# Attention and feed-forward block on eight cores: the weight quarters, the weight requests and the first attention step in another order

**Profile.** The page is one execution under the profiler, slowest core; times in us unless marked ns, Lnnn a source line. Parts: engine busy times, 40 slices in busy tenths (PEclk is TensorE's granted clock), DMA queues, the critical chain, the costliest instruction groups (busy, mean ns, idle before and its releaser), DMA issues. The chain is left out here.

```text
span 369.5 us, 6313 instructions; the slowest of 8 cores (361.0 to 369.5 us)
## 1 busy us (share of the span) xinstructions
PE 316.9 (86%) x2270; PEld 220.1 (60%) x2270; DVE 285.1 (77%) x537; ACT 221.8 (60%) x353; POOL 183.1 (50%) x242
## 2 busy tenths in 40 slices
PE   0599999799999998999999986598888856898975
PEld 0356687577777777778777642166665644665432
DVE  0879987178647589699998968989999968965873
ACT  1664547525666464564555402579999778876841
POOL 2664774345644344565554310368777387642300
PEclk9999999989999999999999999679999999999999
DMA  6989803035434471226256859248799995100001
GB/s 131 322 287 272 271 3 115 1 114 186 120 131 128 177 239 36 84 83 216 71 197 207 310 142 300 71 106 210 268 211 270 291 281 197 57 4 0 2 1 57
DMA packets 19507, 56.94 MB, mean 154 GB/s; under 512 B 2578, under 2 KB 3346, under 8 KB 18452
## 3 DMA queue, kind: packets, MB, share of 16 engines
q1 hardware_dynamic: 19184, 56.01, 49.9%
q10 hardware_dynamic: 292, 0.53, 0.6%
HBM read 55.88 MB, written 0.66 MB: 153 GB/s over the span
## 5 line engine op out<-in xcount | busy, mean ns | idle before, releaser
L937 POOL TENSOR_TENSOR f_ffn_low<-f_ffn,f_w_high 128x512 fp32r<-128x512 f32 x32 | 48.5, 1516 | 66.1 <-ACT f_w_high L1112 66.1
L431 DVE CUSTOM_DVE_ANT_0 d_scores<-d_ps,key_scales_bcast 128x1024 f32<-128x1024 f32 x64 | 75.9, 1219 | 6.8 <-ACT d_steps L367 2.8
L367 ACT ACTIVATE d_steps<-d_scores,d_bias,query_scales 128x2048 uint16<-128x2048 f32 x32 | 67.6, 2114 | 9.3 <-POOL d_bias L321 9.2
L585 PE MATMUL d_ps<-key_stepsT,query_stepsT 128*128 128x512 bf16 x128 | 40.5, 403 | 14.2 <-DVE d_max L431 13.5
L605 PE MATMUL d_pp<-identb,d_steps 128*128 128x128 bf16 x512 | 35.8, 222 | 6.6 <-DVE d_stepsT L455 4.0
L605 PEld LDWEIGHTS d_pp<-identb,d_steps 128*128 128x128 bf16 x512 | 30.0, 99 | 9.3 <-DVE d_stepsT L455 5.2
L937 POOL TENSOR_TENSOR f_ctx_split_v<-ctxT,f_ctx_split_v 128x512 fp32r<-128x512 f32 x16 | 22.5, 1412 | 18.9 <-ACT f_ctx_split_v L1112 18.9
L615 PEld LDWEIGHTS d_po<-value_steps,d_stepsT 128*128 128x128 f16 x512 | 20.6, 96 | 14.0 <-DVE d_stepsT L455 2.9
L360 ACT COPY d_stepsT<-d_pp 128x512 uint32<-128x512 uint32 x41 | 23.3, 595 | 8.9 <-PE d_pp L605 8.9
L1252 ACT ACTIVATE f_gelu<-f_ph,f_bias 128x256 f32<-128x256 f32 x16 | 7.6, 473 | 33.8 <-PE f_ph L1651 33.8
L320 POOL TENSOR_SCALAR d_minus_largest<-d_max,d_minus_sq 128x1 f32<-128x1 f32 x32 | 11.9, 373 | 29.7 <-DVE d_max L431 28.2
(11 more groups left out here) (298 smaller groups left out, 814.2 us busy)
## 6 DMA issues: line engine op xcount, KB each, us to landing
key_scales_bcast<-s_sk_early SPq DMA_DIRECT2D x16, 768.0 KB, 9.7
f_ffn<-in_ffn SPq DMA_DIRECT2D x16, 640.0 KB, 5.6
values_and_weights<-in_w1T SPq DMA_DIRECT2D x8, 512.0 KB, 6.6
values_and_weights<-in_w2T SPq DMA_DIRECT2D x8, 512.0 KB, 6.8
key_scales_bcast<-s_sk_late SPq DMA_DIRECT2D x16, 256.0 KB, 9.1
weight_blocks<-in_w2T SPq DMA_DIRECT2D x4, 1024.0 KB, 15.4
ctxT<-in_ctxT SPq DMA_DIRECT2D x3, 1024.0 KB, 13.8
ctxT<-in_w1T SPq DMA_DIRECT2D x2, 1024.0 KB, 7.6
```

The lines of the kernel that those rows point to most:

```text
L367: act.activation(PI[:, j, :], S[:, j, :], ACT.Exp, bias=nb[:, w, j:j + 1], scale=c["sq"][:, w % QT, HG * (w // QT) + j:HG * (w // QT) + j ...
L431: dve.tensor_tensor_reduce(S[:, j, h * HALF:(h + 1) * HALF], PS[:, u % 2, :], SK[:, SLOT_OF[head % RING], h * HALF:(h + 1) * HALF], 1.0, - ...
L585: last = pe.matmul(PS[:, h, q * 512:(q + 1) * 512], Q[:, w % QT, w // QT, j, :], K[:, w // QT, at:at + 512], start=True, stop=True)
L937: return eng.tensor_tensor(out.bitcast(F32R), x, y, ALU.subtract)
```

**Old kernel.**

| what | value |
|---|---|
| time, median of 3 runs | 386.12 us (372.19 to 389.32) |
| profiled execution, its own time | 371.2 us |
| its span, slowest core | 369.5 us (cores 361.0 to 369.5) |
| busy share of the span: TensorE, VectorE, ScalarE, GpSimd | 86%, 77%, 60%, 50% |
| mean granted TensorE clock, slowest core | 0.982 |
| bytes moved, mean rate | 56.94 MB, 154 GB/s |

**Computes.**

```python
x = x + _L0_xattn_ref(_layernorm(x), ctx_2048)      # per-expert product, 8-bit rounding
x = x + _L0_ffn_ref(_layernorm(x), ...)             # GELU feed-forward with adapters
x = x + _L1_xattn_ref(_layernorm(x), ctx_2048, ...) # attention of 16 heads, below
x = x + _L1_ffn_ref(_layernorm(x), ...)             # ternary-weight feed-forward, below

# _L1_xattn_ref, all 2048 tokens attend to all 2048 keys, head size 32
q = _fq_sym(q * scale, axis=-1); k = _fq_sym(k, axis=-1); v = _fq_sym(v, axis=2)
attn = softmax(einsum('bhqd,bhkd->bhqk', q, k))
attn = _fq_unsigned(attn, axis=-1)                  # rounded to 255 levels
out = einsum('bhqk,bhkd->bhqd', attn, v) @ Wp + bp

# _L1_ffn_ref, weights rounded to -1, 0, 1 before they are used
h = square(relu(_bitlinear(x, w1, g1)))             # d_model 512, d_ff 2048
out = _bitlinear(h, w2, g2)
```

**Change tried.**

- GpSimd rounds two weight quarters as soon as the third layer normalisation of both tiles is done, and one more before the first bias; then one quarter a head (two at head 1 of step 0), and none in step 7. Before, it was none for the first two heads and two for head 3 of steps 1 to 3.
- The projection weight is requested ahead of the key scales of heads 5 to 8, and weight blocks 5 and 6 ahead of the key scales of heads 9 to 12. Block 7 follows them.
- ScalarE zeroes the query buffer, with an activation of scale 0 over 128x2048 values; before, GpSimd did it with a memset.
- In step 0 ScalarE computes the first three exponentials without a copy between them and catches up with seven copies later; TensorE has two filler products after each of the first six halves, and transposes the first three halves earlier.

```diff
+    CATCH_UP = {(0, 3): (0, 1, 2), (1, 0): (3, 4, 5), (1, 1): (6,)}
     STEP = float(2 ** 24)
-    TERNARY = ((0, 0, 1, 1),) + 3 * ((1, 1, 1, 2),) + 3 * ((1, 1, 1, 1),) + ((1, 1, 1, 0),)
+    ROUNDED_EARLY, TERNARY = (2, 1), ((1, 2, 1, 1),) + 6 * ((1, 1, 1, 1),) + ((0, 0, 0, 0),)
...
+            sp.dma_start(c["wp"][:, :, :], a["Wp"].rearrange("(k p) n -> p k n", p=P)).then_inc(wp_in, 16)
             load_keys(5, 6, 7, 8)
-            sp.dma_start(c["wp"][:, :, :], a["Wp"].rearrange("(k p) n -> p k n", p=P)).then_inc(wp_in, 16)
-            load_keys(9, 10, 11, 12)
             load_w(5)
             load_w(6)
+            load_keys(9, 10, 11, 12)
             load_w(7)
             load_keys(13, 14, 15)
...
             blocks_left = [(n, i) for n in range(2 * NB) for i in range(HG)]
+            for _ in range(ROUNDED_EARLY[0]):
+                ternary(*blocks_left.pop(0))
             pool.wait_ge(nsq_s, 1)
+            for _ in range(ROUNDED_EARLY[1]):
+                ternary(*blocks_left.pop(0))
...
                     if (w, j) == (0, 0):
                         beside()
+                    if w == 0 and j < HG - 1:
+                        continue
+                    if (w, j) in CATCH_UP:
+                        for u in CATCH_UP[w, j]:
+                            copy_out(0, u)
+                    if w == 0 or (w, j) == (1, 0):
+                        continue
                     before = w - 1 if j == 0 else w
                     for u in on_act(before):
-                        if (u // 2 + 1) % HG == j and before >= 0:
+                        if (u // 2 + 1) % HG == j:
                             copy_out(before, u)
...
             for u in range(U):
                 scores(0, u)
                 beside(u)
+                if u < U - 2:
+                    keep_busy(pe, c, PP[2], 2)
+                if u == U - 2:
+                    transposes(0, 0)
+            transposes(0, 1)
             for u in range(2):
                 scores(1, u)
+            transposes(0, 2)
             for w in range(NW - 1):
                 for j in range(HG):
-                    transposes(w, 2 * j)
-                    transposes(w, 2 * j + 1)
+                    for u in (2 * j, 2 * j + 1):
+                        if (w, u) > (0, 2):
+                            transposes(w, u)
...
-                pool.wait_ge(vr_s, len(CHUNKS_OF_V))
-                pool.memset(qz.bitcast(F32), 0.0).then_inc(qz_s, 1)
                 for n in range(2 * QT, 3 * QT):
                     power(n)
+                pool.wait_ge(z_s, 3 * QT)
                 on_gpsimd(pool)
...
                 act.copy(SKT[0:H * TL, 0, :], KTR[0:H * TL, 0:P]).then_inc(of_act_s, 1)
+                act.wait_ge(vr_s, len(CHUNKS_OF_V))
+                act.activation(blocks(qz.bitcast(F32), P), c["ones"][:, :].unsqueeze(1).to_broadcast([P, 16, P]), ACT.Copy, scale=0.0).then_inc(qz_s, 1)
```

**Estimate beforehand.** VectorE was taken to set the pace, about 11.2 us per attention step, with gains only where it idles: 371.2 - 5.0 - 2.3 = 363.9 us, plus 0.6 us allowed, 364.5 us; range 360.5 to 369.0 in 8 of 10 cases.

**After the run.** The edit saved 0.8% of the run time.

The changed kernel takes 369.2 us where the kernel before took 372.2 us: 0.992 of its time, 95% interval 0.9892 to 0.9949. That is a real gain, but 3 us and not the nearly 7 us forecast, and the time lies just above the range. The forecast started from a profiled execution of 371.2 us; set beside that one, the profiled execution after the change is 2.0 us shorter. The medians of all executions (369.32 and 379.15 us) include some in which one die ran at a lower clock; the ratio leaves them out.

A forecast was written before the change was run, and what follows sets the result against it.

The forecast's parts named there:

- steps 5 and 6: Attention steps where VectorE lost 2.4 us to a late exponential and 2.5 us to key scales; all 5.0 us taken off.
- the first steps: Attention steps 0 and 1: fillers and earlier transposes keep the clock up; VectorE gains 2.3 us in step 1, none in 0.
- waits that might return: Allowance of 0.6 us for waits that come back, raising the sum from 363.9 to 364.5 us.
- The step that failed: Block 5 requested in step 2, blocks 6 and 7 in steps 3 and 4, so step 5 carries key scales alone.
- the way to the other side: Fillers don't lift the clock, and blocks 5 and 6 delay key scales of heads 9 to 12 by 5 us: about 373 us.
- Zeroing: On ScalarE, about 2.1 us, fitting in the 3.19 us that it stands idle: no cost.
- early quarters: Weight quarters rounded early on an idle GpSimd: no gain by themselves.

**Why the prediction was wrong.**

**Where the time went.** The forecast was 364.5 us: from 371.2 us it took 5.0 us in steps 5 and 6 and 2.3 us in the first steps, and gave back 0.6 us for waits that might return. Measured were 369.2 us, a ratio of 0.992 (0.9892 to 0.9949). The main cause is that the earlier requests of weights made key scales late in two steps that had no such wait before: on the slowest core step 2 became 1.8 us and step 4 2.1 us longer than the 11.21 us of a step without a wait, 3.9 us of the 7 us won elsewhere. For step 4 the cause is shown: one weight block of 1 MB was requested ahead of its key scales. For step 2 the earlier requests are needed, but how they act stays open. Of the 4.7 us between forecast and measurement, these waits less the 0.6 us allowed make 3.3 us, 0.5 us of the first steps did not come, and 1.5 us were lost in the last product; 0.4 us came back by an earlier start of the attention and 0.2 us in steps 5 and 6.

**Steps 5 and 6: right.** The forecast took 5.0 us off, for GpSimd's late weight block and for key scales that shared the queue with three blocks. Step 5 fell from 13.71 to 11.21 us and step 6 from 14.04 to 11.38 us, 5.2 us together.

**The step that failed.** The forecast said that block 5 would come in step 2 and block 6 in step 3 at no price, "so that step 5 carries key scales alone". It looked at the step that the blocks left and not at the steps that they went to. In the kernel before, the key scales of heads 9 to 11 landed 4.5 to 10.6 us after their requests on core 3, and without a wait they are used 10.7 to 11.3 us after the request of their second part. One more transfer of 1 MB ahead of them used that up: after the change they landed in 9.4 to 12.8 us on the same core. With block 6 alone put back behind heads 9 to 12, step 4 fell to 11.21 us on all eight cores (11.88 to 13.41 us in the changed kernel). The time of that kernel moved little: its ratio was 0.9897 (0.9868 to 0.9926), within the interval of the changed kernel, since step 2 kept its waits on three cores and one of them ended it, after 92.0 us of attention. On the cores without any wait attention took 88.9 us, 7.1 us less than the 96.06 us that the forecast started from and close to its 7.3 us. The delay was named in the forecast as the way to the other side, but only along with a low clock; a slower kernel was given 0.04, and all waits that come back were put at 0.6 us, where 3.9 us were measured.

The Trainium skill, page "DMA: Bandwidth & Descriptors", section "Queues, rings and completion order", says that each DMA engine consumes the descriptors of a ring in ring order. By that rule a weight block asked for first goes first, and step 4 agrees: the same three key scales landed after 11.6 us in the median with the block ahead of them, and without it after 8.3 us in the kernel before and 5.6 us with the block put back behind them.

**Step 2: shown in part.** Its waits (12.99 us instead of 11.21 us on the slowest core) need the requests of the change: with the new first step alone, step 2 was 11.2 us on all eight cores. But there nothing that was moved stood ahead of the late key scales in the core's own queue. The projection weight, requested at 227.4 us, had landed after 11.9 us, 3 us before the request of head 5, and block 5 was requested behind head 8:

```profile
227.42 0.43 SPq L283 DMA_DIRECT2D wp_scaled<-in_Wp  x1
242.46 0.32 SPq L113 DMA_DIRECT2D key_scales_bcast<-s_sk_early  x1
```

Still the key scales of heads 6 and 7 landed up to 11.9 us after their requests, against up to 10.9 us in the kernel before. In that stretch the DMA engines of the slowest core were as busy as those of a core without waits, and moved less:

```profile
245.00:255.00 10.00, 9.15 (x139) 6.71 (x136) 9.64 (x18) 9.18 (x13) 7.18 (x16) 1.00 0.98 186
```

```profile
245.00:255.00 10.00, 9.05 (x141) 6.60 (x139) 10.00 (x19) 9.17 (x12) 6.97 (x16) 1.00 0.99 305
```

The first line is core 3 and the second core 0 (the last two numbers are the DMA engines' busy share and GB/s; the two cores did not have the same transfers under way). The new first step takes part too: it left head 7 10.1 us from request to use instead of 11.0 us. No single request accounts for the waits. With only a quarter of each of the weight blocks 5 to 7 transferred, step 2 was still 13.1 us on one core; with the new first step and the projection weight moved ahead, and no block in it, up to 12.2 us; with the projection weight put back behind heads 5 to 8, block 5 in place and block 6 behind heads 9 to 12, up to 14.5 us. In the five kernels with the new first step and moved requests, 15 of the 17 cores with such a wait began the attention 228 us into their span or later, the other two at 227.7 and 227.9 us; six more cores began as late and had no wait. Cores that begin early are up to 6.5 us ahead of them, each by its own span, and have asked for their next transfers. That the cores slow each other's transfers fits this, but no run here took the other cores' transfers away, so it stays open.

**The first steps: right in kind, a little too large.** The forecast gave 2.3 us, all in step 1, for the fillers, the early transposes and ScalarE's head start. Steps 0, 1 and 2 gained 0.2, 1.1 and 0.5 us (step 2 without its new waits), 1.8 us. With the first step's changes alone the kernel had a ratio of 0.9941 (0.9911 to 0.9971), and with the requests, rounding and zeroing alone 0.9983 (0.9964 to 1.0001). The two gains add up to about the 0.8% of the whole. By these two ratios most of what the change brings is the first step's order, not the requests on which two thirds of the forecast rested. The granted clock between 235 and 245 us rose from 0.55 to 1.00, as was forecast; it was 1.00 on all eight cores with the first step's changes alone, and 0.59 to 0.70 on four cores without them. The gap of VectorE in step 1 shrank from 1.31 to 0.64 us and didn't vanish: TensorE still had transposes ahead of the scores there, and had waited 0.72 us for one of ScalarE's copies.

**Zeroing and early quarters.** ScalarE took 1.91 us for the zeroing, where 2.1 us was forecast, inside idle time: right. The early quarters cost no time, as was forecast, but they did slow VectorE while it had time to spare, as told below.

**A term that was absent.** In the profiled execution the last product of the slowest core took 5.18 us after the change and 3.61 us before, with a granted clock of 0.86 instead of 1.00 from 355 to 367 us. Before the change the same product took 5.1 us on cores 4 and 7, after it 5.0 and 5.2 us on cores 0 and 3. No part of the change touches it, and which core it meets differs; nothing here shows why it met the slowest one after the change and not before. It hides 1.5 of the 3.5 us by which that core was ahead at its last score tile.

**What to carry to other kernels.**

When a request moves ahead of another in a queue, price the one that it now stands before: its time from request to landing, plus the new transfer, against the time until its use. Here a landing took up to 10.6 us of the 10.7 to 11.3 us that there were before anything was moved, and one transfer of 1 MB made that step 0.7 to 2.2 us longer on all eight cores. Of the orders tried the one with the shortest steps asked for block 6 after the key scales that are wanted sooner, and the block still came in time: asked for some 10 us later, it made no step longer. And the core's own queue is not all there is to look at: in step 2 it held nothing new ahead of the key scales that came late.

**What the runs showed of the hardware.**

While GpSimd rounded its first early quarter, two instructions of VectorE became slower. In the timeline, before the change:

```profile
218.77 0.69 DVE L1346 TENSOR_TENSOR f_qk_rounded<-f_qk,f_rq 128x512 int16<-128x512 f32 x1
...
219.49 0.29 DVE L1360 CAST f_qk_steps<-f_qk_rounded 128x512 bf16<-128x512 int16 x1
```

and after it:

```profile
218.25 0.69 POOL L309 TENSOR_SCALAR d_w_rounded<-ctxT,weight_inverse 128x512 int16<-128x512 f32 x1 [0.69 <-DVE f_z L1317]
...
218.34 1.13 DVE L1366 TENSOR_TENSOR f_qk_rounded<-f_qk,f_rq 128x512 int16<-128x512 f32 x1
...
219.02 0.93 POOL L310 TENSOR_SCALAR ctxT<-d_w_rounded 128x512 bf16<-128x512 int16 x1
...
219.50 0.58 DVE L1380 CAST f_qk_steps<-f_qk_rounded 128x512 bf16<-128x512 int16 x1
```

The product with two inputs in SBUF took 1.13 instead of 0.69 us and the cast 0.58 instead of 0.29 us, and GpSimd's second instruction 0.93 us where it takes 0.61 us elsewhere. The 0.7 us of VectorE fell into its wait for TensorE's next product and cost nothing. The Trainium skill, page "SBUF — State Buffer", section "Who interferes with whom", says that GpSimd's ports are also VectorE's second pair, and that this pair is an exclusive lock. The trace agrees roughly: the three are longer by 0.44, 0.29 and 0.32 us, where the other engine's instruction had 0.60, 0.45 and 0.45 us left to run.

The other surprise was how far transfers of one size can be stretched. In the kernel before, the second part of a head's key scales landed 4.5 us after its request on one core (core 4, head 5) and 16.2 us after it on another (core 3, head 14, behind the three weight blocks).
